# A decoder layer on one core: the low halves of four transposed tiles move from VectorE to ScalarE and GpSimd

**Trace summary.** The page is one execution under the profiler, slowest core; times in us unless marked ns, Lnnn a source line. Parts: engine busy times, 40 slices in busy tenths (PEclk is TensorE's granted clock), DMA queues, the critical chain, the costliest instruction groups (busy, mean ns, idle before and its releaser), DMA issues.

```text
span 880.5 us, 14077 instructions
## 1 busy us (share of the span) xinstructions
PE 854.2 (97%) x4380; PEld 707.8 (80%) x4380; DVE 574.1 (65%) x890; ACT 379.8 (43%) x608; POOL 371.8 (42%) x384
## 2 busy tenths in 40 slices
PE   8999999999989999999999999999999999999995
PEld 6888888888867777777887688888888888888884
DVE  6666765675659999999859875554455544555431
ACT  5313322232123533444463145555555555555552
POOL 1200000001026587542533162566665666656644
PEclk9999999999999999999999999999999999999998
DMA  8500000000016543331220277988998888989866
GB/s 284 207 1 1 0 0 0 0 0 1 12 48 191 157 144 108 112 114 39 70 82 7 73 258 228 196 218 203 205 188 192 216 208 203 190 189 219 202 120 85
DMA packets 50962, 109.45 MB, mean 124 GB/s; under 512 B 8880, under 2 KB 11440, under 8 KB 50800
## 3 DMA queue, kind: packets, MB, share of 16 engines
q0 software_dynamic: 17024, 40.48, 25.3%
q1 hardware_dynamic: 33904, 68.55, 24.0%
HBM read 78.35 MB, written 30.65 MB: 124 GB/s over the span
## 4 chain that ended last, share of the span: by engine, by line
PE 78%; DVE 16%; issue 4%; ACT 1%; POOL 0%; DMA 0%; DVEq 0%; POOLq 0%; ACTq 0%
PE PS L198 20%; PE PS L200 20%; PE PS L199 20%; PE PS L209 6%; DVE QY L967 5%; PE PS L1558 4%; PE PS L639 2%; PE PS L568 2%; DVE term L961 2%; DVE term L951 1%; DVE term L954 1%; PE PS L1495 1%; PE PS L1485 1%; DVE X L476 1%; PE PS L1494 1%
## 5 line engine op out<-in xcount | busy, mean ns | idle before, releaser
L198 PE MATMUL PS<-QY_rounded,wh 128*128 128x512 f32 (+1 forms) x376 | 153.6, 409 | 0.0
L200 PE MATMUL PS<-QY_rounded,wl 128*128 128x512 f32 (+1 forms) x376 | 146.8, 390 | 0.0
L1276 POOL DMA_INDIRECT out_y<-QY,idy x72 | 113.1, 1571 | 43.9 <-ACT QY L1367 28.4
L199 PE MATMUL PS<-QY_rounded,wh 128*128 128x512 f32 (+1 forms) x312 | 120.3, 386 | 0.0
L1828 DVE TENSOR_TENSOR hTl<-hh,hTh 128x512 fp32r<-128x512 f32 (+1 forms) x39 | 26.5, 680 | 110.2 <-ACT hTh L1348 110.2
L1253 POOL DMA_INDIRECT xg<-xs_d,idx x64 | 77.0, 1203 | 28.9 <-issue 14.2
L209 PE MATMUL PS<-qER,Tz 128*128 128x288 f32 x320 | 82.8, 414 | 3.0 <-DVE low_rounded L807 2.4
L268 POOL TENSOR_SCALAR var_eps<-mean_var 128x2 f32<-128x2 f32 x14 | 4.9, 350 | 188.7 <-DVE mean_var L393 188.7
L200 PEld LDWEIGHTS PS<-QY_rounded,wl 128*128 128x128 f32 x376 | 71.0, 189 | 15.1
L209 PE MATMUL PS<-prod,Tz 128*128 128x288 f32 x320 | 80.6, 407 | 0.1
L198 PEld LDWEIGHTS PS<-QY_rounded,wh 128*128 128x128 f32 x376 | 71.4, 190 | 11.4
(11 more groups left out here) (229 smaller groups left out, 1861.3 us busy)
## 6 DMA issues: line engine op xcount, KB each, us to landing
ws<-in_gu_w SPq DMA_DIRECT2D x38, 512.0 KB, 5.1
ws<-in_dn_w SPq DMA_DIRECT2D x20, 512.0 KB, 6.3
C<-in_ctx SPq DMA_DIRECT2D x32, 256.0 KB, 2.5
Tz<-kpad_d SPq DMA_DIRECT2D x32, 256.0 KB, 3.1
xs_d<-xn SPq DMA_DIRECT2D x16, 256.0 KB, 2.0
out_y<-X SPq DMA_DIRECT2D x16, 256.0 KB, 7.6
X<-in_x SPq DMA_DIRECT2D x1, 3072.0 KB, 17.7
out_y<-QY,idy POOLq DMA_INDIRECT x72, 5.3
```

The lines of the kernel that those rows point to most:

```text
L198: pe.matmul(out_, lh, rh, start=first, stop=False)
L199: pe.matmul(out_, lh, rl, start=False, stop=False)
L200: return pe.matmul(out_, ll, rh, start=False, stop=last)
L1276: nc.gpsimd.indirect_dma_start(out=out, out_offset=bass.IndirectOffsetOnAxis(ap=idy[:, t:t + 1], axis=0), in_=yo[:, t], in_offset=None, co ...
```

**Starting point.**

| what | value |
|---|---|
| median time | 882.88 us |
| the profiled execution's own time, and its span | 882.33 us, 880.5 us |
| busy: TensorE, VectorE, ScalarE, GpSimd | 854.2, 574.1, 379.8, 371.8 us |
| shares of the chain that ended last: TensorE, VectorE | 78%, 16% |
| convolution matmuls (L209), two groups of 320 | 82.8 and 80.6 us busy |
| VectorE's reduction (L967), 32 times | 72.8 us busy, 2274 ns each |

**Reference program.**

```python
x = x + attention(layernorm(x))
# the convolution: 32 heads (h) of 8 channels (i, j), 512 positions (l)
kv = einsum('bhil,bhjl->bijhl', k_, v_)          # k_ and v_ are both the context
y = irfft(rfft(kv, 2 * L) * rfft(ssm_kernel, 2 * L))[..., :L]
out = einsum('bijhl,bhil->bjhl', y + kv * D, layernorm(x))
x = x + out
x = x + experts(layernorm(x))                    # top 4 of 16, and a shared one
```

**Change tried.** In heads 21, 23, 25 and 27 ScalarE copies the transposed tile out of PSUM a second time, unrounded, into a new SBUF tile `raw3`. GpSimd subtracts the high half from that copy, in place of VectorE's subtraction from PSUM. VectorE (before it reads the head) and TensorE (before it overwrites the half) now wait for ScalarE's two copies; TensorE waited for the low half. VectorE's low halves of the later tiles stay as they were.

```diff
                 act.activation(high_tile(n).rearrange(...), in_gaps(h % 2), ACT.Copy).then_inc(xT_hi, 1)
+                if n > 0:
+                    act.wait_ge(xT_lo, n)
+                act.activation(raw3[:].rearrange("p c (b n) -> p c b n", n=ODD), in_gaps(h % 2), ACT.Copy).then_inc(raw_done, 1)
...
+        def x3_low_early(pool, n):
+            pool.wait_ge(xT_hi, n + 1)
+            pool.wait_ge(raw_done, n + 1)
+            nc.gpsimd.tensor_tensor(low_tile(n), raw3[:], high_tile(n).bitcast(F32), ALU.subtract).then_inc(xT_lo, 1)
+
         def x3_low(dve, n):
             dve.wait_ge(xT_hi, n + 1)
-            if n < EARLY:
-                dve.tensor_tensor(low_tile(n).rearrange(...), in_gaps(normal_head(n) % 2),
-                                  high_tile(n).bitcast(F32).rearrange(...), ALU.subtract).then_inc(xT_lo, 1)
-            else:
-                dve.tensor_tensor(low_tile(n), bank_chunks(6 + n % 2), high_tile(n).bitcast(F32), ALU.subtract).then_inc(xT_lo, 1)
+            if n == EARLY:
+                dve.wait_ge(xT_lo, EARLY)
+            dve.tensor_tensor(low_tile(n), bank_chunks(6 + n % 2), high_tile(n).bitcast(F32), ALU.subtract).then_inc(xT_lo, 1)
...
+        raw3, raw_done = sb2("raw3", [P, DC, P]), sem("raw_done")
...   # GpSimd, after products(pool, i, 1) and rstd3
+                    for e in range(EARLY):
+                        if 2 * i == normal_head(e) + 1:
+                            x3_low_early(pool, e)
...   # VectorE
                         if h == normal_head(e):
-                            dve.wait_ge(xT_hi, e + 1)
+                            dve.wait_ge(raw_done, e + 1)
                     terms_ahead(h // 2, h % 2)
...
-                        if h == normal_head(e):
-                            x3_low(dve, e)
...   # TensorE
                         if h == normal_head(e) + 2:
-                            pe.wait_ge(xT_lo, e + 1)
+                            pe.wait_ge(xT_hi, e + 1)
+                            pe.wait_ge(raw_done, e + 1)
```

More of the change, by code:

```diff
@@ L802, in x3_high @@
                 act.activation(high_tile(n), bank_chunks(6 + n % 2), ACT.Copy).then_inc(xT_hi, 1)
+        def x3_low_early(pool, n):
+            pool.wait_ge(xT_hi, n + 1)
+            pool.wait_ge(raw_done, n + 1)
+            nc.gpsimd.tensor_tensor(low_tile(n), raw3[:], high_tile(n).bitcast(F32), ALU.subtract).then_inc(xT_lo, 1)
         def x3_low(dve, n):
             dve.wait_ge(xT_hi, n + 1)
-            if n < EARLY:
-                dve.tensor_tensor(low_tile(n).rearrange("p c (b n) -> p c b n", n=ODD), in_gaps(normal_head(n) % 2),
-                                  high_tile(n).bitcast(F32).rearrange("p c (b n) -> p c b n", n=ODD), ALU.subtract).then_inc(xT_lo, 1)
-            else:
-                dve.tensor_tensor(low_tile(n), bank_chunks(6 + n % 2), high_tile(n).bitcast(F32), ALU.subtract).then_inc(xT_lo, 1)
+            if n == EARLY:
+                dve.wait_ge(xT_lo, EARLY)
+            dve.tensor_tensor(low_tile(n), bank_chunks(6 + n % 2), high_tile(n).bitcast(F32), ALU.subtract).then_inc(xT_lo, 1)
         def store_rows(sp, n):
```

**Estimate beforehand.** VectorE and TensorE were taken to run almost in step, TensorE waiting a little for VectorE. Three subtractions removed give 1.8 us, less 0.4 us of contention, so 1.4 us: 881.4 us, between 879.9 and 883.0.

**Outcome.** The edit hardly moved the run time (-0.25%).

| | time, median (lowest to highest) | ratio to before, 95% interval |
|---|---|---|
| before | 882.75 us (881.9 to 883.53, 10 runs) | |
| with the change | 880.27 us (879.34 to 882.24, 10 runs) | 0.9975 (0.9967 to 0.9982) |
| with the change, a second series | 880.96 us (878.73 to 881.59, 8 runs) beside 882.59 us | 0.9974 (0.9964 to 0.9985) |

The kernel became faster by about 2.2 us (0.0025 x 882.75); by the interval of the first series, 1.6 to 2.9 us.

A forecast was written before the change was run, and what follows sets the result against it.

The forecast's parts named there:

- The first three tiles: Convolution heads: each of the first three VectorE subtractions removed gives VectorE and TensorE 0.60 us, 1.8 us in all.
- the fourth shows no wait of TensorE and gives almost nothing there: Fourth subtraction removed: almost no gain on TensorE, which is then just ending the head before.
- TensorE's release: Convolution: TensorE waits for low halves, 2.4 us in three waits; it starts right behind the subtraction and carries 1.4 us on.
- The price: VectorE's multiply of two SBUF operands overlaps GpSimd's products: 0.15 us in each of three heads, about 0.4 us lost.
- GpSimd's subtraction at 0.95 us: Four added GpSimd subtractions of 512 elements: about 0.95 us each, half of 1.89 us for 1,024; nothing waits soon.
- The other side: Multiply wholly on GpSimd's work in four heads: loses 3.5 us against 1.8, 884.6 us; slower by over 0.2%: 0.08.

The follow-up runs named there:

- the late release: Against the changed kernel, TensorE waits again for the low half, which GpSimd now makes; ratio to before 0.9993, and 0.9999 when run again.

**Why the prediction was right, and where it was not.**

The main cause of the measured gain: VectorE no longer makes four low halves, at 0.60 us each, and TensorE, which may start a head of the convolution only when VectorE is done with the one two before it, waits 1.2 us for VectorE in place of 2.7 us. Counted from VectorE's addition in head 18, TensorE began head 30, the last but one, 1.84 us sooner, and the stretch from that addition to the first one behind the convolution took 73.66 us in place of 75.50, also 1.84 us less. On VectorE that is 2.40 us of subtractions gone and 0.56 us back in longer multiplies, held up by GpSimd's products. Everything behind starts that much sooner. Both sides count: with the subtractions put back on VectorE, and TensorE still released early, the kernel took 0.9995 of the time before; with them on GpSimd, but TensorE waiting for their end, 0.9993 and 0.9999 in two series.

- **Forecast: 881.4 us, 1.4 us less, in 879.9 to 883.0.** Measured: 880.27 us, about 2.2 us less (1.6 to 2.9), of which the trace shows 1.84 us in the stretch. The way and the range were right, the middle too cautious, and the largest chance (0.59) stood on a change within 0.2%, where 0.25% was measured (0.18 to 0.33). The forecast's own sum, 882.88 less 1.4, gives 881.5 us. The remaining 0.4 us lies within the interval and is not explained here.
- **The first three tiles: 1.8 us less 0.4 us of contention.** This held, size and mechanism: TensorE began head 27, which follows the release of the third tile, 1.41 us sooner than before. The whole stretch, less the 0.41 us that the fourth tile gave when moved alone, gives 1.43 us.
- **The step that failed: "the fourth shows no wait of TensorE and gives almost nothing there".** Moved alone, the fourth tile shortened the stretch by 0.41 us: to 0.02 us, 0.60 us of subtraction less 0.21 us for longer multiplies. The list of waits had shown TensorE's matmuls without idle time there, but before the change the weight load of head 29 waited 0.58 us for the fourth low half, and heads 29 and 30 began 5.15 and 4.95 us after the head ahead of them, against 4.85 us each once it was moved.
- **TensorE's release.** The prediction treated it as the way the gain is passed on, and it is one half of it. With TensorE waiting for GpSimd's half, one profiled execution had TensorE's head 30 and the end of the stretch 1.59 us later than with the change (a stretch of 75.25 us); in another GpSimd was done in time and the stretch was 73.66 us. The early release alone, with the subtractions on VectorE and read from SBUF, won nothing: TensorE waited 2.4 us for VectorE's terms and the stretch was 75.77 us. One of those subtractions took 2.07 us beside a product of GpSimd, so the price of the release by itself stays open.
- **The price, 0.4 us of contention in three heads.** It was 0.56 us for all four tiles, of which 0.21 us came with the fourth when it was moved alone; that leaves 0.35 us. The even 0.15 us in each of three heads was luck: the multiplies of heads 21, 23 and 25 got 0.29, 0.04 and 0.28 us longer, and that of head 26 0.22 us shorter. The product that the prediction called nearly over when the multiply starts, at 366.73 us, had ended at 366.08 us. The new subtraction did hold up GpSimd's product behind it, as foretold, by up to 0.94 us, but without the subtractions on GpSimd the stretch was 73.61 us against 73.66: the multiply behind the one that was held met less of the next product.
- **GpSimd's subtraction at 0.95 us.** It takes 1.27 us.
- **The other side.** The forecast's way to a slower kernel was a multiply that falls wholly onto GpSimd's work in each of four heads. It did happen, for one multiply in the kernel with the late release (2.34 us), but not in the change.

On the contention, the Trainium skill's page "SBUF — State Buffer", in its section on who interferes with whom, says that a VectorE instruction with two SBUF inputs contends with a GpSimd instruction that reads SBUF, that the pair of ports they share is an exclusive lock, and that the order of issue decides which of them is held up. The traces here agree: with the change, a multiply that started at 392.44 us while a product ran until 393.23 us ended at 394.05 us, 0.82 us after it, against 0.95 us for a whole multiply alone. The same holds for all 31 multiplies that took over 1.05 us in this stretch of the eight profiles: each began while a product ran and ended 0.81 to 0.83 us after it. The multiply that takes one operand from PSUM took 1.21 to 1.22 us, and the reduction 2.27 to 2.29 us, beside GpSimd's work or not.

**What to carry to other kernels.**

When two engines run almost in step, each holds the other in turn, and neither a list of waits nor a row without gaps tells alone what a piece of work is worth. The waits left out the fourth tile: TensorE's matmuls showed no idle time there, yet two heads took 0.40 us longer. The row without gaps left out that an instruction can be held while it runs: a multiply of 0.95 us took 1.27 us. So follow one mark on each engine from a fixed start, before and after, here the first addition behind the convolution on VectorE and the start of head 30 on TensorE. Look for instructions that take longer than they do alone, and for what ended just before them. Then ask what the moved row will meet: here the gain depended on when GpSimd's products started, and a wait put on TensorE, which was idle for only 1.2 us, took most of it back.

**What the runs showed of the hardware that was not expected.**

- One GpSimd instruction, the power function on one element of each partition (L779), took 0.57 us in some places and 1.40 us in others, in the same kernel. In the changed kernel both profiles had 0.57, 1.40, 0.57 and about 1.40 us for its four tiles in the convolution; with the late release, one profile had 1.40 us for the second tile and the other 0.57.
- In the profile before, TensorE's granted clock was 0.52 of full speed from 416 to 418 us and 0.62 from 418 to 420 us, so for most of that time at the lower of its two levels, 1.2 GHz, after it had been fully busy since 400 us. With the change it was 1.00 there. It moved nothing behind it: from VectorE's first addition behind the convolution to the reduction of the router's logits it was 38.81 us before and 38.80 us after.
- Ahead of the stretch, two profiles of the changed kernel differ by 1.63 us, of which 1.40 us had arisen before the first keys were computed at about 25 us. A difference of some 2 us between two single profiles is best read from a stretch with a fixed start, not from the spans.
